# Spectral mix of a Fourier tower with both kx halves in one product, and the token layers' first norm in two parts

### What is the reference?

```python
def _fourier_layer(v, W1, W2):                     # 4 layers, 12 x 12 modes, 32 channels, batch 32, 64 x 64 pixels
    x_ft = jnp.fft.rfft2(v)
    out1 = jnp.einsum('bixy,ioxy->boxy', x_ft[:, :, :M1, :M2], W1)     # kx 0..11
    out2 = jnp.einsum('bixy,ioxy->boxy', x_ft[:, :, -M1:, :M2], W2)    # kx -12..-1
    ...
    return jnp.fft.irfft2(out_ft, s=(Sx, Sy))
for i in range(L):                                 # the tower
    x1 = _fourier_layer(v, W1, W2)
    x2 = jnp.einsum('bcxy,cd->bdxy', v, w_w[i]) + w_b[i][None, :, None, None]
    v = batch_norm(x1 + x2)                        # relu, but for the last layer
for i in range(DEPTH):                             # 4 token layers on 2048 x 64 tokens
    h = _layernorm(x, ln1_g[i], ln1_b[i])
    x = x + _linear_attn(h, Wq[i], Wk[i], Wv[i], Wo[i], bo[i])
    h = _layernorm(x, ln2_g[i], ln2_b[i])
    x = x + gelu(h @ W1[i] + b1[i]) @ W2[i] + b2[i]
```

### Which lines change?

Two parts. In layers 0 to 2 the last four of six k take their spectra from four buffers D: rows 64h to 64h+63 hold the spectrum's half h in columns of half h, and zeros in the columns of the other half. One product with 128 rows and 64 columns then gives both halves, so a k has 24 products instead of 48. ScalarE copies into D (two copies of 64 x 768 for each k). The zeros are written by VectorE for k = 2 (two fills of 64 x 768) and by GpSimd for k = 3 and 4 (one fill of 128 x 1536 each); k = 5 takes k = 2's buffer with its zeros. D for k = 3 and 4 lies where the weights of ky 0 to 3 were, so its fills wait for the mix of k = 0 and 1. In the token layers the first norm of groups 0 to 2 stands ahead of the turn of group 3, and group 3's norm stands between the query products of the other groups.

```diff
+        TWIN = 2
+        D = {k: t.rearrange("p (e x h n) -> p e x h n", e=2, x=MODES, h=2)
+             for k, t in ((2, A[:, 6144:6144 + 2 * KW]), (3, r_ky[:, 0:2 * KW]), (4, r_ky[:, 2 * KW:4 * KW]), (5, A[:, 6144:6144 + 2 * KW]))}
...
+            def zeros(l, k):                                   # GpSimd
+                pool.wait_ge(s_mix, KYP * l + k - 2)
+                nc.gpsimd.memset(D[k].rearrange("p e x h n -> p (e x h n)"), 0.0).then_inc(s_room, 1)
...
             for l in range(1, L):
                 for ky in range(MODES):
                     negate(l, ky)
+                    if l < L - 1 and ky in (7, 9):
+                        zeros(l, 3 + (ky - 7) // 2)
...
+                    act.wait_ge(s_S, FU * l)                   # ScalarE
+                for k in range(TWIN, KYP):
+                    if l == 0:
+                        act.wait_ge(s_min, k + 1)
+                    if k < KYP - 1:
+                        act.wait_ge(s_zeros if k == TWIN else s_room, 2 * l + (2 if k == TWIN else k - TWIN))
+                    else:
+                        act.wait_ge(s_mix, KYP * l + TWIN + 1)
+                    for h in range(2):
+                        rows = slice(64 * h, 64 * (h + 1))
+                        half = MZ[rows, 1024 * k:1024 * (k + 1)].rearrange("p (e i x b) -> p e x i b", e=2, i=PAIRS, b=2)
+                        last = nc.scalar.copy(D[k][rows, :, :, h, :].rearrange("p e x (i b) -> p e x i b", b=2), half[:, :, 0:MODES])
+                    last.then_inc(s_twin, 1)
...
+                for h in range(2):                             # VectorE
+                    nc.vector.memset(D[TWIN][64 * (1 - h):64 * (2 - h), :, :, h, :], 0.0).then_inc(s_zeros, 1)
...
-                    src = bank(2 * (k % 4), 2).rearrange("p (h j b) -> p b h j", h=2, b=BATCH)
+                    order = "p (h j b) -> p b h j" if k < TWIN else "p (j h b) -> p b h j"
+                    src = bank(2 * (k % 4), 2).rearrange(order, h=2, b=BATCH)
...
+                    if twin:                                   # TensorE
+                        pe.wait_ge(s_twin, (KYP - TWIN) * l + k - TWIN + 1)
                     for kx in range(MODES):
                         for par in range(2):
+                            if twin:
+                                at = 1024 * (k % 4) + 2 * BATCH * kx
+                                last = nc.tensor.matmul(ps[64 * par:64 * (par + 1), at:at + 2 * BATCH], W[2 * k + par][:, kx, :],
+                                                        D[k][:, par, kx].rearrange("p h n -> p (h n)"), start=True, stop=True,
+                                                        tile_position=(0, 64 * par))
+                                continue
...
+            turn_tokens(0)                                     # TensorE, token layers
+            turn_tokens(1)
+            pe.wait_ge(s_cst, 16)
+            centre_tokens(0)
+            turn_tokens(2)
+            centre_tokens(1)
+            centre_tokens(2)
+            for g in range(G - 1):
+                pe.wait_ge(s_sq, g + 1)
+                token_variance(g).then_inc(s_var, 1)
+            for g in range(G - 1):
+                pe.wait_ge(s_r, g + 1)
+                spread_over_features(g).then_inc(s_rb, 1)
+            turn_tokens(G - 1)
+            centre_tokens(G - 1)
...
                 for g in range(G):
+                    if l == 0 and g == 1:
+                        pe.wait_ge(s_sq, G)
+                        token_variance(G - 1).then_inc(s_var, 1)
+                    if l == 0 and g == 2:
+                        pe.wait_ge(s_r, G)
+                        spread_over_features(G - 1).then_inc(s_rb, 1)
...
-                scaled(l, 0)
                 if l == 0:
+                    centred_tokens(range(G - 1))               # VectorE, token layers
+                    scaled(0, 0, range(G - 1))
+                    centred_tokens(range(G - 1, G))
                     centre_layer(0)
+                    scaled(0, 0, range(G - 1, G))
+                else:
+                    scaled(l, 0)
```

More of the change, by code:

```diff
@@ L293, in tower_kernel @@
         l_pixels = V[:, BLK * 15:BLK * 16]
-        lift_k = r_ky[:, KW * 3:KW * 3 + 16 * CH]
+        lift_k = spec[:, 0:16 * CH]
+        TWIN = 2
+        D = {k: t.rearrange("p (e x h n) -> p e x h n", e=2, x=MODES, h=2)
+             for k, t in ((2, A[:, 6144:6144 + 2 * KW]), (3, r_ky[:, 0:2 * KW]), (4, r_ky[:, 2 * KW:4 * KW]), (5, A[:, 6144:6144 + 2 * KW]))}
         def bank(i, n=1):
@@ L341, in tower_kernel @@
         s_mix = sem("s_mix")
+        s_zeros = sem("s_zeros")
+        s_room = sem("s_room")
+        s_twin = sem("s_twin")
         s_Z = sem("s_Z")
@@ L450, in _ @@
                 negate(0, ky)
+            zeros(0, 3)
+            zeros(0, 4)
             pool.wait_ge(s_lyt, 2)
             pool.wait_ge(s_mask, 16)
-            pool.wait_ge(s_mix, 2)
             nc.gpsimd.tensor_tensor(lift_k.rearrange("p (k c) -> p k c", c=CH), lift_w[:, :].unsqueeze(1).broadcast_to([P, 16, CH]),
@@ L553, in _, with zeros @@
             nc.vector.tensor_copy(lift_w[:, :], bank(2)[:, 0:CH]).then_inc(s_lyt, 1)
+            def zeros():
+                for h in range(2):
+                    nc.vector.memset(D[TWIN][64 * (1 - h):64 * (2 - h), :, :, h, :], 0.0).then_inc(s_zeros, 1)
+            zeros()
             for k in range(KYP):
@@ L604, in _ @@
                     break
+                if l:
+                    zeros()
                 for k in range(KYP):
                     dve.wait_ge(s_mix, KYP * l + k + 1)
-                    src = bank(2 * (k % 4), 2).rearrange("p (h j b) -> p b h j", h=2, b=BATCH)
+                    order = "p (h j b) -> p b h j" if k < TWIN else "p (j h b) -> p b h j"
+                    src = bank(2 * (k % 4), 2).rearrange(order, h=2, b=BATCH)
                     dst = MZ[:, 1024 * k:1024 * (k + 1)].rearrange("p (b h j) -> p b h j", h=2, j=16)
@@ L946, in _ @@
                             pe.wait_ge(s_Z, KYP * l + k - 3)
+                    twin = l < L - 1 and k >= TWIN
+                    if twin:
+                        pe.wait_ge(s_twin, (KYP - TWIN) * l + k - TWIN + 1)
                     for kx in range(MODES):
                         for par in range(2):
+                            if twin:
[4 more added lines that the diff above has]
+                                continue
                             for kxh in range(2):
@@ L1280, in token_kernel @@
         s_ff2 = sem("s_ff2")
[L1281 to L1285, removed]
         s_nT = sem("s_nT")
@@ L1416, in _, with raw_tokens, deviation @@
             nc.scalar.dma_start(wl[:, 0, :], layers[0]).then_inc(s_wl[0], 16)
[L1417 to L1425, removed]
+            def raw_tokens(groups):
+                for g in groups:
+                    act.wait_ge(s_utr, g + 1)
+                    nc.scalar.copy(part(h0T, g), bank(g, 0)).then_inc(s_uraw, 1)
+            def deviation(n, ready, done, groups=range(G)):
+                for g in groups:
                     act.wait_ge(ready, n * G + g + 1)
@@ L1435, in preload, with square @@
                 nc.scalar.activation(tiny[:, 1 + loads[0]:2 + loads[0]], tiny[:, 0:1], f)
-            def square(l, which):
-                for g in range(G):
+            def square(l, which, groups=range(G)):
+                for g in groups:
                     n = 2 * l + which
@@ L1446, in _ @@
             for l in range(DEPTH):
+                if l == 0:
+                    act.wait_ge(s_tiny, 1)
                 preload(ACT.Sqrt)
-                square(l, 0)
-                deviation(2 * l, s_var, s_ln)
+                for groups in (range(G - 1), range(G - 1, G)) if l == 0 else (range(G),):
+                    if l == 0:
+                        raw_tokens(groups)
+                    square(l, 0, groups)
+                    deviation(2 * l, s_var, s_ln, groups)
                 preload(ACT.Exp)
@@ L1481, in _ @@
                 act.wait_ge(s_x, (2 * DEPTH - 1) * G + g + 1)
-                nc.scalar.activation(part(sqT, g), part(xT, g), ACT.Square).then_inc(s_zsq, 1)
-            deviation(0, s_zvar, s_zdev)
+                nc.scalar.activation(part(sqT, g), part(xT, g), ACT.Square).then_inc(s_sq, 1)
+            deviation(2 * DEPTH, s_var, s_ln)
             preload(ACT.Exp)
@@ L1523, in _, with centred_tokens @@
             nc.vector.memset(tiny[:, 0:1], EPS).then_inc(s_tiny, 1)
-            for g in range(G):
-                dve.wait_ge(s_ucen, g + 1)
-                nc.vector.tensor_copy(part(u0T, g), bank(g, 1)).then_inc(s_u0T, 1)
+            def centred_tokens(groups):
+                for g in groups:
+                    dve.wait_ge(s_ucen, g + 1)
+                    nc.vector.tensor_copy(part(u0T, g), bank(g, 1)).then_inc(s_u0T, 1)
             def centre_layer(l):
@@ L1538, in centre_layer, with scaled @@
                     last.then_inc(s_wcen, 1)
-            def scaled(l, which):
```

(35 more changed lines are left out.)

### Where does the old version spend its time?

One profiled execution on the slowest core, in us unless ns is written; L12 is line 12 of the kernel. 1 busy time (PEld: TensorE's weight loads), 2 busy tenths in 40 slices (PEclk: granted clock), 3 DMA queues, 4 the chain that ended last, 5 costly groups with the idle time before them and its releaser, 6 DMA issues.

```text
span 751.6 us, 26857 instructions
## 1 busy us (share of the span) xinstructions
PE 636.4 (85%) x12441; PEld 450.0 (60%) x12441; DVE 546.6 (73%) x816; ACT 364.3 (48%) x523; POOL 71.2 (9%) x126
## 2 busy tenths in 40 slices
PE   6789986677899977767899968888797999999997
PEld 4677764234777764325877753342554887777744
DVE  3567888996567789995588789997752768667463
ACT  0025458900035459600144565747323778887763
POOL 3100000001000000002000000001000323233200
PEclk9799998999699998999799988999999999999999
DMA  9100010004100110013000010013004100000001
GB/s 344 55 3 24 24 43 3 2 1 140 34 3 26 36 31 1 2 35 137 3 24 24 24 30 1 2 49 135 5 16 143 66 3 2 1 3 2 1 1 30
DMA packets 14072, 28.28 MB, mean 38 GB/s; under 512 B 5628, under 2 KB 6396, under 8 KB 13832
## 3 DMA queue, kind: packets, MB, share of 16 engines
q1 hardware_dynamic: 13672, 25.90, 10.4%
q10 hardware_dynamic: 288, 0.66, 0.3%
HBM read 25.51 MB, written 1.05 MB: 35 GB/s over the span
## 4 chain that ended last, share of the span: by engine, by line
PE 55%; DVE 24%; ACT 13%; issue 5%; DMA 2%; POOL 1%; SPq 0%; DVEq 0%; ACTq 0%
PE ps L991 12%; PE ps L1008 9%; DVE A L569 8%; PE ps L954 6%; ACT V L492 6%; DVE A L576 5%; PE ps L860 5%; ACT V L471 3%; ACT gl L1476 3%; PE tps L1720 2%; PE tps L1713 2%; DVE stats L627 2%; PE ps L1093 1%; DVE A L618 1%; PE ps L848 1%
## 5 line engine op out<-in xcount | busy, mean ns | idle before, releaser
L492 ACT ACTIVATE V<-ps,wts 128x1024 f32<-128x1024 f32 x96 | 101.8, 1111 | 247.2 <-PE ps L991 247.2
L627 DVE BATCH_NORM_STATS2 stats<-V 128x6 f32<-128x512 f32 x192 | 117.7, 677 | 24.5 <-ACT V L492 24.5
L991 PE MATMUL ps<-tab,A 64*128 64x128 f32 x1536 | 104.8, 282 | 13.5 <-ACT V L492 7.8
L991 PEld LDWEIGHTS ps<-tab,A 64*128 64x128 f32 x1536 | 91.5, 188 | 37.7 <-issue 22.6
L860 PE MATMUL ps<-A,tab 128*128 128x384 f32 x192 | 76.1, 544 | 35.5 <-DVE A L576 35.5
L569 DVE STREAM_TRANSPOSE A<-V 128x2048 f32<-128x2048 f32 (+1 forms) x48 | 101.3, 2140 | 2.1 <-ACT V L471 2.1
L471 ACT ACTIVATE V<-V,small 128x2048 f32<-128x2048 f32 (+1 forms) x54 | 97.8, 1893 | 3.8 <-DVE small L674 3.8
L860 PEld LDWEIGHTS ps<-A,tab 128*128 128x128 f32 x192 | 37.6, 206 | 77.8 <-DVE A L576 59.2
L618 DVE STREAM_TRANSPOSE A<-ps 128x2048 f32<-128x2048 f32 (+1 forms) x27 | 55.4, 2070 | 26.5 <-PE ps L978 26.5
L576 DVE STREAM_TRANSPOSE A<-ps 128x1024 f32<-128x1024 f32 x48 | 56.4, 1214 | 7.5 <-PE ps L835 4.3
L848 PE MATMUL ps<-A,tab 32*32 32x512 f32 x1152 | 42.4, 602 | 8.0 <-DVE A L569 8.0
(11 more groups left out here) (262 smaller groups left out, 933.9 us busy)
## 6 DMA issues: line engine op xcount, KB each, us to landing
A<-in_modes SPq DMA_DIRECT2D x32, 384.0 KB, 4.2
r_ky<-in_modes SPq DMA_DIRECT2D x16, 384.0 KB, 3.1
wl<-in_layers SPq DMA_DIRECT2D x3, 452.0 KB, 4.5
V<-in_pixels SPq DMA_DIRECT2D x1, 1024.0 KB, 13.3
wm<-in_mixture SPq DMA_DIRECT2D x1, 874.5 KB, 7.5
tab<-in_table SPq DMA_DIRECT2D x1, 656.5 KB
A<-in_turned SPq DMA_DIRECT2D x1, 512.0 KB
tower_out<-A SPq DMA_DIRECT2D x4, 128.0 KB, 2.3
```

Source lines behind the costliest of these rows:

```text
L492: nc.scalar.activation(Vm[:, 2 * h:2 * h + 2, r, 512 * q:512 * (q + 1)], bank(half_of_u(q, r) + 2 * h, 2).rearrange("p (m n) -> p m n", m= ...
L627: last = nc.vector.bn_stats(stats[:, 16 * q + 4 * r + m, :], Vm[:, m, r, 512 * q:512 * (q + 1)])
L991: last = nc.tensor.matmul(ps[:, at:at + P], G[(2 * q + quad) % 4][rows, x:x + P], inv_y[rows, :], start=step < 2 and quad == 0, stop=step ...
```

### What were the times without the change?

| what | value |
|---|---|
| median of 3 runs | 753.75 us (748.63 to 753.83) |
| profiled execution | 753.4 us, span 751.6 us, mean granted clock 0.942 |
| busy | PE 636.4 us (85%), DVE 546.6 (73%), ACT 364.3 (48%), POOL 71.2 (9%) |
| chain that ended last, by engine | PE 55%, DVE 24%, ACT 13%, issue 5%, DMA 2% |
| chain that ended last, L954 | 6% |
| mix of layer 0 on the chain | 20.37 to 37.15 us |
| mix of layer 1 on the chain | 184.32 to 199.66 us |
| mix of layer 2 on the chain | 347.76 to 362.88 us |
| granted clock, 183 to 187 / 187 to 190 / 190 to 199.6 us | 1.00 / 0.91 / 0.50 |
| idle TensorE before L954, "issue", all layers | 26.4 us in 26 gaps |

### What happened to the run time?

Change in run time: -1.3%.

The changed kernel takes 741.6 us (median of 4 runs, 738.68 to 745.07) against 753.69 us: ratio 0.9872, 95% interval 0.9833 to 0.9911 (the two medians alone divide to 0.984). The profiled execution took 743.07 us, span 741.3 us, mean granted clock 0.959. One kernel further down, whose combined products are cut in two, had two of its four runs in a slower state, the profiled one among them, and its ratio is taken from the other two.

What follows compares the result with a forecast made beforehand. The prediction took TensorE to bound the kernel where the change acts. From 753.75 us it took 8 us for the mix and 2 for the token layers: 743.75, say 744 us, 8 in 10 between 736 and 753.

Steps and rivals of the forecast that it cites:

- One combined k takes 1.3 to 1.7 us, about what it takes now.: Mix of layers 0 to 2: one k of whole-height products takes 1.3 to 1.7 us of TensorE at full clock.
- Perhaps a clock that falls later.: Mix: besides fewer gaps, TensorE's granted clock might fall later; no size of its own was given.
- The sum of the mix, 8 us: Mix ends after about 12 us in layer 0 (saves 5), 13.5 in layers 1 and 2 (saves 1.7 each): 8 us.
- the chain of fills and copies: Mix: copies into D take 0.85 us each, 6.8 us for four k; GpSimd's fills at most 2.4 us each.
- One group instead of four has to be turned, centred and normed between them: Token layers, last octet to first query reduction: only one group's work remains, about 7 us, saving 2 us.
- the way to the other side: Mix: whole-height products slower, clock low, 2 us more a layer, about 758 us; slower by over 1% had chance 0.07.

### Why was the prediction right, and which step of it failed?

The time was 741.6 us where 744 was forecast. That the number holds is luck: two errors of opposite sign nearly cancel. The mix was worth more than the 8 us forecast (with it changed alone the kernel gained 16.5 us, 12.1 of them inside the mixes), and the token part, forecast to save 2 us, cost 2 to 6 us.

**The main cause.** The mix had been paced by TensorE's instruction stream, and the change takes a third of its pairs of weight load and product away (384 instead of 576 in each of three layers). With the mix changed alone, the kernel took 735.87 us against 752.35 us. The evidence for the stream: when the old products were given twice their columns, with the same instructions, the granted clock in layer 1's mix rose from 0.67 to 1.00 and TensorE's busy time fell from 13.45 to 9.84 us, yet the mix took 15.58 us instead of 15.27. Runs of 127 or 128 pairs alternated with gaps of 1.54 and 1.55 us. The same run length stood in the old trace: at full clock 127 pairs in 2.06 us and a gap of 1.82 us, at half clock 128 pairs in 3.64 us and a gap of 0.35 us, so 3.9 to 4.0 us for 128 pairs at either clock; at half clock TensorE is busy for nearly all of that. The Trainium skill, "Runtime: NRT & Kernel Launch", section "Instruction fetch mechanics", says that instructions come in blocks of 16 KiB, 256 instructions, and that crossing a block is mostly hidden. The runs agree on the block: 128 pairs are 256 instructions, and the profile's instruction queue q8 moved 98 packets of 1.61 MB in all, 16.4 KB each, in the kernel before, and 93 in the changed one, which has 576 pairs, or 1152 instructions, fewer.

```profile
q8 instruction: 98, 1.61, 0.9%
...
q8 instruction: 93, 1.52, 0.9%
```

The runs do not agree on the hiding, and the measurement decides. With doubled columns, layer 1's mix from 190.1 us on has one such packet in each run of pairs, about 1 us after the run begins, and none in the gaps, so a packet had moved some 2.6 us before the next run began. That the gaps are waits for these blocks is thus inferred from their spacing and their number; what fills the time between packet and run no trace shows, and no run changed how the instructions come.

**"One combined k takes 1.3 to 1.7 us, about what it takes now."** Held: 1.6 us at full clock, where the old k took 1.4. Half the instructions did not halve TensorE's time: old pairs, which alternated between the two halves of the rows, took about half as long as any that did not. When the combined products were cut in two again, a pair took 52 ns at half clock, against 28 ns for the old quarter products; and quarter products that all lay in the same half of the rows took 55 ns. The Trainium skill's "TensorE: Matmul & The Clock Gate", section "Part 3: Packing small matmuls — row/col tiling", says that a weight load overlaps with products in flight only where the row group differs. By that rule the old products would overlap and these would not, and the three numbers agree.

**"Perhaps a clock that falls later."** Held, and undersized. The granted clock was 0.67 in the old mix of layer 1 and 0.87 in the new one, and 0.68 and 1.00 in layer 2. Fewer instructions do not bring that by themselves: with the second half's products left out, also 384 pairs a layer and no copies, the clock was 0.65 in layer 1 and 0.81 in layer 2, and the three mixes took 42.8 us in sum, against 47.1 before and 35.6 after the change. So of the 11.5 us that the mixes lost, a comparison with that run gives 4.3 us to the fewer pairs at a low clock, and the rest came only together with the higher clock. Why the clock stayed up with one kind of product and not with the other is not shown. The two causes don't add as separate terms: with the old number of pairs and their gaps left in place, the higher clock was worth nothing inside layer 1's mix, and 2.4 us over all three. That run of half the products differs from the changed kernel in the copies and in the products' height too, so the split is a bound by comparison, not a measured term.

**The sum of the mix, 8 us** (5, 1.7 and 1.7, which is rather 8.4). This term was too small: the mixes became 11.5 us shorter. Layer 0's mix ended after 12.0 us, as forecast. Layers 1 and 2 were put at 13.5 us and took 12.7 and 10.9. GpSimd's fill had been bounded by 2.4 us and took 1.38, so the chain of fills and copies (0.88 us for one copy, 0.85 forecast) held TensorE up little: in layer 2 by 0.77 us before the first combined k, where GpSimd's negation stood behind its fill and the first copies ended at the same time, and by 0.20 to 0.24 us before the others. An instruction gap of 2.26 us was still there in layer 1. The forecast also left out what follows the mix: the first products of the inverse in layer 1 ran at 1.00 instead of 0.73, and the stretch up to the next product of the inverse along y fell from 6.48 to 5.46 us.

**"One group instead of four has to be turned, centred and normed between them … about 7 us: saves 2."** This is the step that failed. From the octet's landing to the first query reduction took 10.91 us, and 7.80 us with the old order at full clock. The step's first half misread the old order: it was not four groups that had to be turned behind the landing. Three of them, and half of the fourth, had been turned before it, from 572.9 us on, and TensorE then stood idle for 1.93 us, so little time was left to fill with earlier work.

```profile
575.62 0.61 PE L1700 MATMUL tps<-r_ky,spec 128*128 128x128 f32 x4
578.16 0.84 PE L1704 MATMUL tps<-r_ky 128*128 128x128 f32 x4 [1.93 <-DMA r_ky<-tower_out]
```

The other half counted the work left after the landing and not what stood in front of it. In the changed kernel the octet landed at 565.78 us, while TensorE was at the norm of groups 0 to 2, and its group was turned at 570.30. With that turn alone moved ahead, the stretch fell to 9.65 us. In the changed kernel VectorE, whose program has group 3's scaling ahead of the first query reduction, also waited 1.55 us for a spread that TensorE did behind group 1's products. Behind the reduction another 3.0 us went: 164.61 us to the end at a clock of 0.96, against 161.64 us at 0.99 with the old order. All four profiles with the new order have 164.6 us or more there; of four with the old order three have 161.6 us, and the kernel before has 164.14. The change in the token layers alone made the old kernel slower by 0.4% (754.63 against 752.35 us); beside the new mix the difference was larger, 741.6 against 735.87 us, from runs taken at different times. Why the clock fell behind the new order each time was not settled: the kernel before, with the old order, shows such a fall too.

**"At the half clock 3.6 us a k instead of 2.9", the way to the other side.** Its premise was off. The combined products of a k were not slower than its quarter products together: the first combined k of layer 1, mostly at half clock, took 2.5 us from its first weight load to the next k's, 52 ns a pair; the old k took 96 x 28 ns = 2.7 us there. Waits for fills and copies were short, and the clock came back within 3.4 us, so nothing was left of it.

### What carries over to other kernels?

Where TensorE's trace shows runs of 127 or 128 pairs of weight load and product with gaps for "issue" between them, count instructions, not columns: larger products help even if the array gains nothing, and a higher clock alone goes for the most part into longer gaps. When work is begun early "while the data is on its way", look at when the data lands and how long the engine really stands idle until then, and put the late group's first step where no engine has other work in front of it at that time. A change with two parts should be timed in parts: here one gained 2.3% and the other gave back 0.4% to 1%.

### What did the runs show of the hardware?

- With products of 64 x 64 weights TensorE got through 128 pairs of float32 weight load and product per 3.3 to 4.0 us once the mix was under way, whether the granted clock was 1.00 or 0.50; at full clock it was busy for only 2.1 us of it. The first 234 and 258 pairs of the old mixes in layers 1 and 2 came without a gap.
- Giving a 64 x 64 product twice the columns, 64 instead of 32, cost TensorE little at full clock (128 pairs in 2.19 us, against 127 in 2.06 us) and the granted clock was 1.00 in all three mixes, where the kernel before had 0.76, 0.67 and 0.68. Useless columns made that kernel 0.6% faster (745.78 us, ratio 0.9943).
- The fill of 128 x 1536 float32 by GpSimd took 1.38 us, 0.9 ns a column; its negation of 384 columns takes 589 ns, 1.5 ns a column.
